# Attention kernel: the weighing of a long step done in one piece, ahead of the first head's transposes

### Which function is being tuned?

```python
scores = jnp.einsum('bhqd,bhkd->bhqk', q, k) / jnp.sqrt(jnp.float32(f))
scores = scores + alibi[None]
scores = jnp.where(causal == 0, -1000000000.0, scores)
weights = jax.nn.softmax(scores, axis=-1)
attn = jnp.einsum('bhqk,bhkd->bhqd', weights, v).transpose(0, 2, 1, 3)
```

### What was edited?

In steps 6 to 13 the weighing, which was cut in two halves (one ahead of the first head's transposes, one behind the second scores), is done whole ahead of the first head's transposes. ScalarE's copy of the weighed output moves from behind the second head's exponential to ahead of the first head's copies out of the ring, in the same steps. The other steps are as they were.

```diff
                         else:
+                            copy_o(n, t - 1)
                             evacuate(n, t, 0)
                             exp(n, t + 1, 1)
-                            copy_o(n, t - 1)
                         evacuate(n, t, 1)
...
                         ahead = len(wide_chunks(t + 2)) if t + 2 < NT else 0
-                        cut = (t + 1) // 2 if ahead == 2 else t
                         if ahead:
                             score(n, t + 2, 0)
                         if t:
-                            weigh(n, u, t - 1, range(0, cut))
+                            weigh(n, u, t - 1, range(t))
                         turn(n, t, 0)
                         if ahead == 2:
                             score(n, t + 2, 1)
-                            weigh(n, u, t - 1, range(cut, t))
                         turn(n, t, 1)
                         if t:
                             turn_o(n, t - 1)
```

### Where does the old version spend its time?

How to read it: one execution, slowest core, us unless ns; L and a number is a source line. 1 busy time by engine, 2 the same in 40 slices (tenths; PEclk the granted TensorE clock), 3 DMA queues, 4 the chain that set the end, 5 groups by cost and what they waited for, 6 DMA issues and landing times. The chain is left out here.

```text
span 3149.0 us, 65013 instructions
## 1 busy us (share of the span) xinstructions
PE 2763.2 (88%) x22514; PEld 2219.9 (70%) x22514; DVE 1784.4 (57%) x3601; ACT 1424.1 (45%) x2637; POOL 1136.4 (36%) x1015
## 2 busy tenths in 40 slices
PE   5867839999989999999999999899689899899898
PEld 4655727777777767777777777777667777777776
DVE  6555626656655655565565566566354654654644
ACT  2000025655656656566565556556243243343332
POOL 3354541333144133314404322430544344344344
PEclk9988969999999999999999999999899999999999
DMA  5555640110111011011101101101322312323211
GB/s 151 153 136 143 157 150 17 63 58 13 62 59 52 23 62 58 14 61 59 46 29 63 55 17 62 59 16 59 115 67 67 121 60 68 120 67 112 73 64 61
DMA packets 146674, 227.64 MB, mean 72 GB/s; under 512 B 18468, under 2 KB 96036, under 8 KB 139816
## 3 DMA queue, kind: packets, MB, share of 16 engines
q1 hardware_dynamic: 141352, 206.80, 20.8%
q10 hardware_dynamic: 4992, 16.41, 1.4%
HBM read 148.69 MB, written 74.45 MB: 71 GB/s over the span
## 5 line engine op out<-in xcount | busy, mean ns | idle before, releaser
L670 DVE CUSTOM_DVE_ANT_0 rows<-ps_s,bias 128x1024 f32<-128x1024 f32 (+6 forms) x482 | 479.9, 1033 | 336.1 <-PE ps_s L744 336.1
L614 ACT ACTIVATE rows<-rows,row_min 128x256 f32<-128x256 f32 (+14 forms) x480 | 600.1, 1253 | 26.0 <-issue 17.1
L622 ACT ACTIVATE pt<-ps_t 128x512 f32<-128x512 f32 (+3 forms) x800 | 402.7, 537 | 414.8 <-PE ps_t L762 413.0
L762 PE MATMUL ps_t<-ident,rows 128*128 128x128 f32 x4320 | 575.1, 281 | 3.8
L782 PE MATMUL ps_v<-pt,v 128*64 128x128 f32 x8704 | 563.9, 278 | 9.2 <-DVE pt L680 8.6
L782 PEld LDWEIGHTS ps_v<-pt,v 128*64 128x64 f32 x8704 | 469.8, 137 | 116.6 <-issue 84.4
L762 PEld LDWEIGHTS ps_t<-ident,rows 128*128 128x128 f32 x4320 | 467.4, 141 | 89.5 <-issue 63.2
L680 DVE COPY pt<-ps_t 128x512 f32<-128x512 f32 (+2 forms) x480 | 280.0, 600 | 227.9 <-PE ps_t L762 222.7
L744 PE MATMUL ps_s<-k_hi,q_hi 64*128 64x512 f32 (+2 forms) x1284 | 283.9, 438 | 142.2 <-DVE row_min L670 75.0
L585 POOL CAST piece_hi<-piece 128x512 fp32r<-128x512 f32 x48 | 29.4, 612 | 777.8 <-DVE lo_max L701 723.1
L744 PEld LDWEIGHTS ps_s<-k_hi,q_hi 64*128 64x128 f32 x1284 | 124.1, 189 | 225.3 <-DVE row_min L670 115.7
(11 more groups left out here) (113 smaller groups left out, 4453.3 us busy)
## 6 DMA issues: line engine op xcount, KB each, us to landing
slab_raw<-in_slabs SPq DMA_DIRECT2D x99, 512.0 KB, 3.4
qk_scratch<-turned_qk SPq DMA_DIRECT2D x544, 64.0 KB, 1.7
q_raw<-qk_scratch SPq DMA_DIRECT2D x17, 1024.0 KB, 5.4
k_raw<-qk_scratch SPq DMA_DIRECT2D x17, 1024.0 KB, 7.1
v<-v_scratch SPq DMA_DIRECT2D x17, 1024.0 KB, 9.3
v_scratch<-v_rows SPq DMA_DIRECT2D x64, 256.0 KB, 2.4
attn_scratch<-o_nat SPq DMA_DIRECT2D x256, 64.0 KB, 1.9
piece<-in_slabs SPq DMA_DIRECT2D x48, 256.0 KB, 3.1
```

The lines of the kernel that those rows point to most:

```text
L614: act.activation(r, r, ACT.Exp, bias=row_min[:, t, head, last:last + 1], scale=-1.0, accum_out=row_sum[:, t, head:head + 1]).then_inc(expe ...
L622: act.activation(pt[:, t % 2, head, k0:k0 + k, :], ps_t[:, bank(e), 0:k * P].rearrange("p (k c) -> p k c", k=k), ACT.Copy).then_inc(out_by ...
L670: dve.tensor_tensor_reduce(rows_of(t)[:, head, k0:k0 + w], ps_s[:, head, 0:w], bias[:, head, off:off + w], 1.0, row_min[:, t, head, c - 1: ...
L762: last = pe.transpose(ps_t[:, bank(e), j * P:(j + 1) * P], rows_of(t)[:, head, (k0 + j) * P:(k0 + j + 1) * P], ident[:])
```

### What were the times without the change?

| | |
|---|---|
| median of three runs | 3155.03 us |
| the profiled execution: its own time, its span | 3150.95 us, 3149.0 us |
| TensorE matmul busy | 2763.2 us, 88% |
| VectorE busy | 1784.4 us, 57% |
| ScalarE busy | 1424.1 us, 45% |
| mean granted TensorE clock | 0.954 |

### What was predicted before the run?

TensorE runs almost without a break in attention, trading with VectorE in steps 6 to 13. Gain 2.8 us against cost 5.0 us a pair, net 2.2 us over 16 pairs, 35 us more: 3190 us, range 3160 to 3212 us.

### What happened to the run time?

New time over old: 1.0135, so slower.

The changed kernel takes 3196.81 us, the median of four runs (3194.69 to 3201.86), against 3154.74 us for the kernel before (3150.43 to 3159.5, four runs): 1.0135 times the time before, with an interval of 1.0116 to 1.0155, or 42 us more. The profiled execution took 3194.69 us with a span of 3192.7 us.

What follows compares the result with a forecast made beforehand.

Steps and rivals of the forecast that it cites:

- The waits of the second scores go: Second scores in steps 6 to 9: TensorE's waits for the first biases vanish with all the weighing there, about 2.0 us a pair.
- a switch between kinds of matmul less: TensorE in eight steps: one change of matmul kind fewer, estimated 0.1 us each, 0.8 us a pair gained.
- Steps 6 to 11 cost 2.1 us a pair: Next scores wait for second biases behind the transposes: 0.6 us in step 11, 0.2 to 0.45 us each in 6 to 10.
- In steps 12 and 13 the VectorE chain stays as long as it was: Biases and ring copies still set the next weighing's start; 1.4 us of moved weighing is added in both steps, 2.9 us.
- the sum itself: Per head pair: cost 5.0 us less gain 2.8 us, net 2.2 us, times 16 pairs: 35 us more, 3190 us.
- ScalarE's earlier output copy is off the path: Moving ScalarE's copy of the weighed output earlier costs nothing, since the weighing ends before the transposes.
- The way to the other side: VectorE gets ahead, its second chain hides behind the transposes; only the 2.8 us gain stays, about 3110 us; faster given 0.10.

### Why was the prediction right, and where it was not?

The prediction was slower, 3190 us (3160 to 3212); measured are 3196.81 us. **The main cause of the loss is that in steps 12 and 13 of each pair nothing but transposes is left behind the second scores, and the transposed output then waits for VectorE's copy out of the three-bank ring, which stands behind VectorE's two second biases: 55.1 us of waits against 9.9 us before.** It is shown from both sides. With the whole weighing in steps 12 and 13 alone the kernel took 3214.52 us against 3155.04 us before, 59 us more. With the changed order kept, but with ScalarE doing that one copy in those two steps, it took 3152.73 us against 3158.5 us before.

Point by point:

- *The waits of the second scores go (gain 2.0 us a pair), and a switch between kinds of matmul less saves an estimated 0.1 us in eight steps.* Right for the waits: in step 6 the wait fell from 0.91 to 0.26 us, and those of 0.59 and 0.48 us in steps 7 and 8 are gone. The 0.1 us for a switch was too small: in step 10 of every second pair, where neither trace shows TensorE waiting, the step went from 8.46 to 8.20 us.
- *Steps 6 to 11 cost 2.1 us a pair, as the next scores wait for the second biases.* Right in the sum (new waits of about 2.0 us a pair), wrong in part of the cause. The next scores wait behind steps 6, 10 and 11 (0.34 us in half of the pairs, 0.36 and 0.63 us in all), but in steps 8 and 9 it is the transposed output that waits, for ScalarE's copy of the second head's first group, 0.67 and 0.39 us (0.22 us of that stood before). With the gain, these steps came out better than forecast: they shrank by 1.1 us a pair, the 0.63 us behind step 11 counted in, where the terms of the prediction give 0.5 us. With the change in steps 6 to 11 alone the kernel was 14 us faster, where the terms of the prediction (2.6 us of gain, 2.1 us of cost, 16 pairs) give 8 us.
- *In steps 12 and 13 the VectorE chain stays as long as it was, and the 1.4 us moved ahead of it are added whole.* Right: both steps together grew by 3.33 us, of which 0.63 us is step 11's second biases, so 2.7 us (0.1 us of it the lower clock in one pair), the 2.9 us of the prediction less 0.2 us for two switches.
- *The failed step is the sum itself: it ends with the waits.* It has no term for the granted clock. TensorE, which had been busy nearly without a break, now idles for 1.65 us in step 12 and for 1.80 us in step 13, and in 12 of 16 pairs the clock then drops from 2.4 to 1.2 GHz for about 3.4 us, so that the unchanged weighing that opens step 14 takes 4.94 us where it took 3.28 us. With ten transposes that compute nothing put into the two waits, the clock stayed up and the kernel took 3180.53 us, 16 us less. So everything but the clock cost about 26 us, where the prediction had 35 us (steps 6 to 11 gained more than it gave them), and the clock about 16 us, where it had none. That the forecast lies within 7 us of the time is in part luck: two errors that cancel.
- *ScalarE's earlier output copy is off the path.* True of its new place, but the prediction stopped there. At its old place it would have been on the path: with it put back the kernel took 3213.59 us, 17 us over the changed kernel. The move is what keeps the new order from costing more.
- *The way to the other side, VectorE's second chain hiding behind the transposes (3110 us),* came up nowhere. Even with ScalarE doing that one copy, the scores behind step 12 still wait 0.41 us for the biases, and the kernel is at 3152.73 us.

On the clock, the page "TensorE: Matmul & The Clock Gate" of the Trainium skill says, under "What's actually happening", that a monitor sets the gate by how busy the array has been of late. The traces agree in kind: with the same instructions behind the waits, the clock fell where TensorE had stood idle for 1.65 and 1.80 us, and stayed up where ten transposes ran in each of the two waits.

### What carries over to other kernels?

When work is moved off a stretch, ask what ran under it: here the second half of the weighing was the only cover for two biases and a copy on VectorE, and the order is good or bad step by step, as those are shorter or longer than what remains (faster by 14 us in steps 6 to 11, slower by 59 us in steps 12 and 13). In a small ring, look at who copies the entry that is three places back, and what stands ahead of that copy in the copier's queue; giving one copy in two steps to the other engine was worth more than the whole change had cost. And price a new wait on a busy TensorE twice: its own length, and what the lower clock makes of the work behind it.

### What did the runs show of the hardware?

- Two idle times of 1.65 and 1.80 us on an otherwise busy TensorE, about 12 us apart, were followed by about 3.4 us at half the granted clock in 12 of 16 pairs. With 1.25 us of transposes in each of them it happened in none of 16.
- The first of them can be enough. With the changed order in steps 12 and 13 alone, in an execution of 3245.66 us, the clock fell behind the wait of 1.65 us in 12 of 16 pairs; in the changed kernel it did so in one. TensorE had been busy for 12.36 of the 14.00 us up to the end of that wait, and for 12.63 of 14.00 us where the transposes filled both waits and the clock stayed up, so the busy time of such a stretch alone does not tell the cases apart.
- A single wait of 1.28 us ahead of the weighing that opens step 14, with shorter ones before it, did not bring the clock down in any of 16 pairs.
- The 10 extra transposes in each of two steps made the kernel faster by 16 us although they compute nothing that is used.
